# Graph attention: turned one-hots made in the maximum sweep and stored, looked-up parts added up by TensorE

## The diff under test

The turned one-hots are made by ScalarE in the maximum sweep, from the same rows of node numbers, and stored in a new array in DRAM; the attention pass loads them where it loaded the rows of numbers. In the attention pass TensorE multiplies the one-hot with each of the three parts and accumulates in PSUM, 24 products of 8 columns where 8 of 24 columns stood; VectorE's reduction and its drain go, and the scores are formed from PSUM.

```diff
 def max_pass(nc, k, r4, table, kept_rows, maxima, lo_rows, turned_rows):
+        lo_all = ph.sb("lo_all", [P, RING, P * CH], BF16)
+        away = ph.sb("away", [P, P * CH], BF16)
+        turned = ph.sb("turned", [P, 2, P * CH], BF16)
...
+                def load_lo(c, q, m):
+                    wait(sp, turn_made[q], c(1, m - 1))
+                    sp.dma_start(lo_all[:, q, :], at(lo_rows, chunk(c, q, m)).partition_broadcast(P)).then_inc(lo_loaded[q], 16)
...
-                stages(sp, [(0, step), (2, keep_rows)])
+                stages(sp, [(0, step), (0, load_lo), (2, keep_rows)])
...
+                def turn(c, q, m):
+                    free, n = two_before(q, m)
+                    act.wait_ge(lo_loaded[q], c(16, m))
+                    act.activation(away[:, :], lo_all[:, q, :], ACT.Square, bias=k["part"][:, :], scale=-1.0)
+                    act.drain()
+                    wait(act, turn_stored[free], c(16, n))
+                    act.activation(turned[:, q % 2], away[:, :], ACT.Relu, bias=1.0, scale=-1.0)
+                    act.drain().then_inc(turn_made[q], 1)
+                    act.wait_ge(turn_made[q], c(1, m))
+                    act.dma_start(at(turned_rows, chunk(c, q, m)), turned[:, q % 2]).then_inc(turn_stored[q], 16)
...
-                stages(act, [(0, store)])
+                stages(act, [(0, turn), (0, store)])
...
 def attention_pass(nc, k, r4, turned_rows, kept_rows, spread, result):
-                    sp.dma_start(lo_all[:, q, :], at(lo_rows, n).partition_broadcast(P)).then_inc(loaded[q], 16)
+                    sp.dma_start(turned[:, q].rearrange("p e j -> p (e j)"), at(turned_rows, n)).then_inc(loaded[q], 16)
...
-                stages(act, [(0, turn), (1, power), (1, make_hot)], DEEP)
+                stages(act, [(1, power), (1, make_hot)], DEEP)
...
-                    pe.wait_ge(turn_made[q], c(1, m))
                     pe.wait_ge(loaded[q], c(64, m))
                     wait(pe, scored[free], c(1, n))
                     for j in range(CH):
-                        ins = pe.matmul(l_ps[q % 2][:, j * 3 * W:(j + 1) * 3 * W], turned[:, q % 2, :, j], tabs[:, q, j, :],
-                                        start=True, stop=True)
+                        for n in range(3):
+                            ins = pe.matmul(l_ps[q % 2][:, j * W:(j + 1) * W], turned[:, q, :, j], tabs[:, q, j, n * W:(n + 1) * W],
+                                            start=n == 0, stop=n == 2, skip_group_check=True)
...
-                    dve.tensor_reduce(own[:, :, :], l_ps[q % 2][:, 0:CH * 3 * W].rearrange("p (t s w) -> p t w s", s=3, w=W),
-                                      axis=AX, op=ALU.add)
-                    dve.drain()
+                    own = l_ps[q % 2][:, 0:CH * W].rearrange("p (t w) -> p t w", w=W)
```

More of the change, by code:

```diff
@@ L1668, in _, with max_pass @@
                 stages(pe, [(0, first_quad), (1, look_up), (0, second_quad)], DEEP)
-def max_pass(nc, k, r4, table, kept_rows, maxima):
+def max_pass(nc, k, r4, table, kept_rows, maxima, lo_rows, turned_rows):
     W = D + 4
@@ L1682, in max_pass @@
         carried = ph.sb("carried", [P, 2, CH, 4])
+        lo_all = ph.sb("lo_all", [P, RING, P * CH], BF16)
+        away = ph.sb("away", [P, P * CH], BF16)
+        turned = ph.sb("turned", [P, 2, P * CH], BF16)
         banks = [ph.ps(f"s{n}", [P, 512]) for n in range(CH)]
         loaded, gathered, masked, chained, stored, rows_stored = (ph.ring(n) for n in ("ld", "ga", "ma", "ch", "st", "rs"))
+        lo_loaded, turn_made, turn_stored = (ph.ring(n) for n in ("ll", "tu", "ts"))
         scored, reduced = ([[ph.sem(f"{n}{q}{h}") for h in range(2)] for q in range(RING)] for n in ("sc", "re"))
@@ L1773, in store, with attention_pass @@
                     act.dma_start(at(maxima, chunk(c, q, m)), carried[:, q % 2].rearrange("p j w -> p (j w)")).then_inc(stored[q], 16)
-                stages(act, [(0, store)])
+                stages(act, [(0, turn), (0, store)])
                 for q in range(RING):
                     act.wait_ge(stored[q], 16 * NI)
-def attention_pass(nc, k, r4, lo_rows, kept_rows, spread, result):
+                    act.wait_ge(turn_stored[q], 16 * NI)
+def attention_pass(nc, k, r4, turned_rows, kept_rows, spread, result):
     W, OUT = 8, 4 * D + 4
@@ L1785, in attention_pass @@
         recs = ph.sb("recs", [P, DEEP, R4["words"]])
-        lo_all = ph.sb("lo_all", [P, DEEP, P * CH], BF16)
+        turned = ph.sb("turned", [P, DEEP, P, CH], BF16)
         rows = ph.sb("rows", [P, DEEP, CH, D + 4])
         tabs = ph.sb("tabs", [P, DEEP, CH, 3 * W], BF16)
-        own = ph.sb("own", [P, CH, W])
         onehot = ph.sb("onehot", [P, HOT, CH, P])
-        away = ph.sb("away", [P, P * CH], BF16)
         apart = ph.sb("apart", [P, 2, CH, P])
-        turned = ph.sb("turned", [P, 2, P, CH], BF16)
         score = ph.sb("score", [P, 2, CH, 4])
@@ L1798, in attention_pass @@
         l_ps = [ph.ps(f"l{r}", [P, 512]) for r in range(2)]
-        loaded, parted, hot, turn_made, looked, scored, powered, built, summed, chained, stored = (
-            ph.ring(n, DEEP) for n in ("ld", "pa", "ho", "tu", "lo", "sd", "po", "bu", "su", "ch", "st"))
+        loaded, parted, hot, looked, scored, powered, built, summed, chained, stored = (
+            ph.ring(n, DEEP) for n in ("ld", "pa", "ho", "lo", "sd", "po", "bu", "su", "ch", "st"))
         spread4 = spread.rearrange("(c t) (n w) -> c n t w", t=CH, w=3 * W)
@@ L1842, in _ @@
             def _(act):
[L1843 to L1851, removed]
                 def make_hot(c, q, m):
@@ L1948, in spline_gnn @@
     lo_rows = dram("lo_rows", [NC, P * CH], BF16)
+    turned_rows = dram("turned_rows", [NC, P, P * CH], BF16)
     sums_att = dram("sums_att", [NC, P, CH * 132])
@@ L2101, in spline_gnn @@
                 load(nc, "sts", [(q_table.rearrange("(p b) w -> p b w", p=P), q_rows[:, :, :])])
-            max_pass(nc, k, r4, q_table, kept_rows, maxima)
+            max_pass(nc, k, r4, q_table, kept_rows, maxima, lo_rows, turned_rows)
             block_sums(nc, "bs5", by_dst, [(4, maxima, largest)])
@@ L2115, in spline_gnn @@
             by_tile(nc, "bm", by_dst, m_parts, 24, m_spread)
-        attention_pass(nc, k, r4, lo_rows, kept_rows, m_spread, sums_att)
+        attention_pass(nc, k, r4, turned_rows, kept_rows, m_spread, sums_att)
         with Phase(nc, "update") as ph:
```

## The program it belongs to

```python
el = jnp.einsum('nhf,hf->nh', feat, attn_l)
er = jnp.einsum('nhf,hf->nh', feat, attn_r)
e = leaky_relu(el[src] + er[dst], 0.2)
emax = segment_max(e, dst)
ee = jnp.exp(e - emax[dst])
denom = segment_sum(ee, dst)
alpha = ee / denom[dst]
agg = segment_sum(feat[src] * alpha[:, :, None], dst)
```

## The kernel as it stood

| what | value |
|---|---|
| median of 3 runs | 20037.24 us (20028.31 to 20040.16) |
| profiled execution, its own time / span | 20022.44 us / 20020.7 us |
| maximum sweep: GpSimd gathers, 1664 | 949 ns each |
| attention pass: starts of GpSimd's weighting (L1827) | 19198.44, 19203.67, 19208.91, 19214.14 us |
| attention pass: ScalarE's two steps for the turned one-hot (L1847, L1850) | 1148 and 1057 ns, 208 times each |
| attention pass, 19200 to 19400 us: busy PE / VectorE / ScalarE / GpSimd | 132.08 / 158.17 / 169.25 / 145.18 us |
| the same stretch: granted clock of TensorE, DMA share | 0.79, 0.76 |

### One profiled run, no edit

How to read it: one execution, slowest core, us unless ns; L and a number is a source line. 1 busy time by engine, 2 the same in 40 slices (tenths; PEclk the granted TensorE clock), 3 DMA queues, 4 the chain that set the end, 5 groups by cost and what they waited for, 6 DMA issues and landing times. The chain is left out here.

```text
span 20020.7 us, 252360 instructions
## 1 busy us (share of the span) xinstructions
PE 11112.2 (56%) x70286; PEld 9134.4 (46%) x70286; DVE 11894.4 (59%) x34275; ACT 4013.6 (20%) x6961; POOL 13576.9 (68%) x13658
## 2 busy tenths in 40 slices
PE   2222054799955555555537745555233348888464
PEld 2111044444435555555523435555233348887464
DVE  6555676555545555555535557777444448887675
ACT  0000075455520000000017740000000000000684
POOL 4777375477757777777727757777677757777673
PEclk7565598899977777777758877777555569999776
DMA  1000243456578888888839989999111111111774
GB/s 27 3 3 3 63 148 124 169 231 232 229 199 257 258 257 258 257 258 258 258 80 285 284 245 318 318 318 306 37 28 28 28 27 33 33 33 30 192 194 96
DMA packets 2286148, 3204.98 MB, mean 160 GB/s; under 512 B 1386086, under 2 KB 1758374, under 8 KB 2260582
## 3 DMA queue, kind: packets, MB, share of 16 engines
q0 software_dynamic: 625184, 1570.57, 27.4%
q1 hardware_dynamic: 1322374, 1308.53, 20.9%
q10 hardware_dynamic: 338496, 324.83, 5.0%
HBM read 1854.66 MB, written 1348.07 MB: 160 GB/s over the span
## 5 line engine op out<-in xcount | busy, mean ns | idle before, releaser
L1092 PE MATMUL c_sums<-c_rows,c_onehot 128*128 128x128 f32 x23296 | 3523.2, 326 | 3002.5 <-DVEq L1067 3002.5
L1092 PEld LDWEIGHTS c_sums<-c_rows,c_onehot 128*128 128x128 f32 x23296 | 3463.4, 242 | 3062.9 <-DVEq L1067 2317.3
L1288 DVE TENSOR_TENSOR c_rows<-c_rows,c_weights 128x256 f32<-128x256 f32 x3328 | 1121.1, 415 | 1654.5 <-DMA c_rows<-z_even,c_recs 1654.5
L555 POOL DMA_INDIRECT rec_dst<-sbp_step_rec,sbp_row x1568 | 1501.2, 957 | 861.8 <-issue 483.2
L1036 POOL DMA_INDIRECT c_rows<-z_conv,c_recs x1664 | 1582.1, 951 | 627.5 <-issue 489.1
L1713 POOL DMA_INDIRECT mx_rows<-q_table,mx_recs x1664 | 1578.6, 949 | 621.7 <-issue 479.3
L1036 POOL DMA_INDIRECT c_rows<-z_odd,c_recs x1664 | 1573.4, 946 | 610.5 <-issue 506.6
L555 POOL DMA_INDIRECT rec_src<-sap_step_rec,sap_row x1568 | 1501.2, 957 | 715.7 <-issue 495.6
L1036 POOL DMA_INDIRECT p_rows<-h_table,p_recs x1664 | 1577.0, 948 | 563.8 <-issue 506.8
L1036 POOL DMA_INDIRECT c_rows<-z_even,c_recs x1664 | 1582.2, 951 | 506.8 <-issue 506.8
L1763 PEld LDWEIGHTS mx_s<-ident,mx_rows 128*128 128x128 f32 x13312 | 1749.9, 191 | 60.2
(11 more groups left out here) (445 smaller groups left out, 20461.1 us busy)
## 6 DMA issues: line engine op xcount, KB each, us to landing
z_conv<-mv_z SPq DMA_DIRECT2D x260, 960.0 KB
z_even<-sbp_product SPq DMA_DIRECT2D x294, 800.0 KB
z_odd<-sbp_product SPq DMA_DIRECT2D x196, 1200.0 KB
sums_pairs<-c_carried ACTq DMA_DIRECT2D x416, 512.0 KB, 4.7
sums_att<-at_carried SPq DMA_DIRECT2D x208, 528.0 KB, 2.9
sums_knots<-kn_carried SPq DMA_DIRECT2D x208, 504.0 KB, 2.8
mv_turn<-turns SPq DMA_DIRECT2D x208, 448.0 KB
at_lo_all<-lo_rows SPq DMA_DIRECT2D x208, 256.0 KB, 3.8
```

The source lines that it names most:

```text
L555: pool.indirect_dma_start(out=rec, out_offset=bass.IndirectOffsetOnAxis(ap=row[:, q, j:j + 1], axis=0), in_=step_rec[:, q, j, :], in_offse ...
L1092: ins = pe.matmul(sums[out](q % 2, j), onehot[:, q % 2, j, :], rhs, start=a == 0, stop=a == len(operands) - 1)
L1288: dve.tensor_tensor(v, v, w[:, j, g].unsqueeze(3).to_broadcast([P, 2, 2, 64]), ALU.mult)
```

## Expected

GpSimd's gathers bound the sweep (nothing counted); a loop of GpSimd's two operations, the rest of the scores and the exponential bounds attention. Saving 208 x 0.27 = 56 us there gave 19980 us, range 19920 to 20045.

## Timing with the edit

The edit hardly moved the run time (-0.3%).

The kernel after takes 19976.74 us (median; 19949.54 to 20012.79 in seven runs), the kernel before, run beside it, 20039.83 us. The ratio is 0.997 with a 95% interval of 0.9957 to 0.9982: some 60 us faster.

What follows compares the result with a forecast made beforehand.

Steps and rivals of the forecast that it cites:

- taking 0.44 us of VectorE work away ahead of a wait gives nothing by itself: Attention pass: removing the reduction and its drain, 0.44 us before an addition held until GpSimd is done, gains nothing alone.
- the hold moves on by one operation and the step loses 0.27 us, 56 us in all: Attention pass: the addition reads PSUM and passes early, the next all-SBUF operation waits; 208 steps save 0.27 us each, 56 us.
- ScalarE's relief of 2.2 us lies outside the loop: Attention pass: ScalarE is relieved of 2.2 us per step, which the limiting loop doesn't contain, so no gain was counted.
- the sweep has room for the added work: Maximum sweep: two ScalarE operations (1.15, 1.06 us) and 256 KB more each read and written per step fit beside GpSimd's gathers; nothing counted.
- the look-up grows to an estimated 2 us on TensorE: Attention pass: look-up grows from 8 multiplications in 0.67 us to 24, an estimated 2 us, while TensorE mostly waits.
- without any hold VectorE's own work sets about 4.7 us per step: Attention pass, case where nothing is held any more: VectorE's work sets about 4.7 us per step, time near 19925 us.

## Afterwards

### Why the prediction was nearly right

The main cause: before the change VectorE's first addition of the scores, with both inputs in SBUF, was held until GpSimd's subtraction ended, and everything behind it up to the exponential waited with it, and GpSimd then for the exponential. These operations form a loop that set the length of the step. In 181 of the 208 steps the addition took longer than 0.24 us, and each of these ended 0.044 to 0.048 us behind the end of a GpSimd operation. The change put one of its inputs into PSUM, the addition passed in 0.19 us (before: 0.488 us on the mean), and the hold fell on the next operation, the leaky ReLU (0.66 us on the mean instead of 0.193). The loop lost one operation. This is shown by a kernel that takes no work from any engine: with the reduction kept and only its result put into PSUM the pass fell by 47.7 us, of 57.5 us with the whole change. And it is shown from the other side: with the first addition done twice, so that no operation of the scores has two SBUF inputs, the leaky ReLU took 0.19 us and the pass fell by another 70 us although VectorE had more to do: the step fell from 4.951 to 4.613 us on the mean.

The page "SBUF — State Buffer" of the Trainium skill says, in its section "Who interferes with whom", that a VectorE instruction with two SBUF inputs contends with a GpSimd instruction that reads SBUF, and that one with at most one SBUF input, outside the two-port modes, does not; by its section "Summary: rules for kernel authors" the second to issue blocks until the first finishes. The traces here agree in both directions: with two SBUF inputs the leaky ReLU of the kernel after took 0.73 us and ended 0.05 us behind GpSimd, and with one the addition took 0.19 us, in 204 of 208 steps wholly within a GpSimd operation.

Point by point:

- That taking 0.44 us of VectorE work away ahead of a wait gives nothing by itself: not tried by itself, as no run took this work away and left the addition held. The kernel that kept the work but moved its result won 47.7 us, so the work was not the main cause. But it lacked 10 us, nearly all in steps in which nothing was held, and there the work did count.
- That the hold moves on by one operation and the step loses 0.27 us, 56 us in all: the step lost 0.278 us and the pass 57.5 us; the forecast of 19980 us stands beside 19976.74 us measured. The 0.27 us were the time from the start of the leaky ReLU (19207.78) to the start of the operation behind it, in the kernel before:

```profile
19208.05 0.19 DVE L1909 TENSOR_TENSOR at_score<-at_score,at_own 128x32 f32<-128x32 f32 x1
```

- That ScalarE's relief of 2.2 us lies outside the loop: this step was only half right. With the turned one-hots moved to the sweep and the reduction kept, the time was that of before (ratio 0.9998, 0.9989 to 1.0008). But with the parts added up by TensorE and the turning left in the attention pass, the step stayed at 5.019 us instead of 4.951: the exponential waited 24.6 us in all for TensorE's sums, against 1.7 us with the whole change. So about 14 of the 57.5 us needed the relief as well, once the hold had moved. The prediction's sum counted all 0.27 us on the moved hold. In the usual step that is what the moved hold gave: the median went from 5.235 us to 4.96 us (starts of GpSimd's multiplication) also in the two kernels that moved the hold without the relief (the parts added up by TensorE alone, and the reduction's result put into PSUM alone). But in part of the steps the wait for TensorE's sums, or VectorE's work with the reduction, was longer, and only with the relief and without the reduction did nearly all 208 steps take 4.96 us. That the sum met the total so closely is in part luck.
- That the sweep has room for the added work: right. Between its first and last gather it took 2080.6 us against 2084.4 us, with ScalarE busy for 44.10 of 200 us and the DMA share risen from 0.19 to 0.36. Apart from gaps in which it waited for nothing that the profile shows, GpSimd waited there only 129 us in front of its gathers, for the edges' records (142 us before).
- That the look-up grows to an estimated 2 us on TensorE, in time in which it mostly waits: 24 products took 1.58 us. In front of the look-up TensorE waited 155 us in all, against 530 us before. The granted clock was 0.77 on the mean of the window from 19200 to 19400 us, 0.79 before.
- That without any hold VectorE's own work sets about 4.7 us per step: somewhat too high. With the addition done twice, where the added one takes 0.11 us until the next begins (19202.60 to 19202.71), the step was 4.613 us on the mean; without it an estimated 4.5 us.

The scatter between runs (20012.77 to 20062.01 us before) is nearly as large as the gain. Where it lies is seen only between kernels, of which one execution each was profiled: the stretch up to the first gather of the sweep, which the change doesn't touch, ended between 16381.4 and 16444.6 us in the six of them. So the lengths of the two passes in the profile showed the effect where the totals alone would have left it near the noise.

### What to carry to other kernels

When a tiny VectorE operation lasts longer than its like and ends just behind a GpSimd operation, look whether it is waiting: each held operation here ended about 0.05 us behind a GpSimd operation. Put one of its inputs into PSUM, and then look for the next operation with two SBUF inputs, because the wait moved there in this kernel (0.19 to 0.66 us). It was gone when no operation of the scores had two SBUF inputs, and an extra sum of 32 numbers into PSUM paid for that, with 70 us less. Work taken away in front of such a wait should win little as long as the wait lasts longer than that work; no run here tried this alone. Work given to an idle engine in another pass was free there (the sweep took 2080.6 us, 2084.4 before). In the pass that it left it was worth nothing while the addition was held, and about 14 us once the hold had moved.

### What the runs showed of the hardware

- A VectorE operation of 0.19 us with two SBUF inputs grew to whatever was left of GpSimd's operation of 1.9 us: the held additions and leaky ReLUs of all these kernels ended 0.044 to 0.050 us behind the end of a GpSimd operation. The eight operations that carry the sums, with one input in PSUM, took 0.35 us each, 3.33 us from the first start to the last end, beside GpSimd's multiplication, with or without other changes.
- One SBUF input was not always enough to pass. The last operation of the scores, a minimum with a constant (one SBUF input, result in SBUF), takes 0.18 us, but in one to three of the first four steps of each kernel it lasted 0.87 to 1.85 us, and it ended 0.034 to 0.039 us behind a GpSimd operation. No run looked for the reason.
- Moving a result of 64 numbers per partition from SBUF to PSUM, with the same operations on every engine, made a 20 ms kernel faster by 0.24% (ratio 0.9976, 0.9967 to 0.9986).
